# Five reorderings in a gather-convolution and mixture-of-experts kernel: who computes the edge terms, and in which order four engines take their work

## Chip, cores and metric

The kernel runs on one NeuronCore of a Trainium2 chip. The metric is the device time of one execution in microseconds, median of several runs. The time before is 1279.72 us, the median of 3 runs (1278.61 to 1281.19).

## What is computed

The reference is one transformer-like layer on x of shape (16, 512, 128), all in fp32:

```python
mod = (silu(c) @ wmod).reshape(16, 6, 1, 128)         # six rows of modulation per sample
h = layernorm(x) * (1 + ca) + sa
x = x + ga * gather_conv(h)                           # the first part
h = layernorm(x) * (1 + cb) + sb
x = x + gb * experts(h)                               # 8 experts, top 2, SiLU-gated, 128 -> 2*256 -> 128
return x

def gather_conv(x):                                   # 8 heads of 16 channels, 32 taps, 64 bins
    wave = (x @ wave_w.T + wave_b).reshape(B, L, 8, 2)
    freq = 1 + sigmoid(wave[..., 0]) * 15
    phase = tanh(wave[..., 1]) * freq
    offs = phase[..., None] + freq[..., None] * (arange(32) - 15.5)
    pos = clip(arange(L)[None, :, None, None] + offs, 0, L - 1)
    gathered = linear interpolation of x (by head) at pos
    kmat = (x @ kernel_w.T + kernel_b).reshape(B, L, 8, 64)
    bins = clip(floor((offs + 256) / 512 * 64), 0, 63)
    w = take_along_axis(kmat, bins, axis=3)
    return einsum('blhs,blhsd->blhd', w, gathered).reshape(B, L, 128) @ out_w.T
```

## The kernel before

Samples are taken two at a time, so there are 8 passes, `i` = 0 to 7. The 1024 tokens of a pass are 8 row groups `r` of 128 tokens; `R = 8 * i + r` counts them through (64 in all). A row group has 8 heads `h`, and a tile `T = 8 * R + h` is one head of one row group: 128 tokens by 512 source positions. So the main loop runs over T = 0 to 511. The gather is done without gathering: for each tile the kernel computes, for each token and source position, how many taps fall there, weighs it with the kernel bins, turns the result and multiplies it with differences of h.

One tile T goes through these steps (engine in brackets; the names are functions of the kernel):

- `gap_on(T)` [TensorE, L1016]: a 32-row matmul into PSUM bank T % 4. It waits until `weighted(T - 4)` has released the bank.
- `gap(T)` [ScalarE, L804]: a ReLU on that bank in place.
- `tile_on(T)` [TensorE, L1021] and `undone_on(T)` [TensorE, L1025]: two more 32-row matmuls that accumulate in it.
- `weighted(T)` [VectorE, L1337]: max and multiply from the bank to `aw[T % 4]`, one or two instructions a tile.
- `turn_tile(T)` [TensorE, L1031]: four 128x128 transposes of `aw` into one of two shared PSUM banks, `ps_t`.
- `tile_evicted(T)`: copies that bank to `att`, on ScalarE for even h (L812) and on VectorE for odd h (L1347).
- `weigh(R, g)` [TensorE, L1052]: 32 small matmuls for four heads, once their `att` are there.

The two `ps_t` banks are handed out in a fixed list, `ORDER`; each use waits for the eviction of the use two places before. TensorE goes by pairs of tiles: at each even h it issues the six 32-row matmuls (`tile_on` of T+2 and T+3, `undone_on` of both, `gap_on` of T+4 and T+5), then `turn_tile(T)`, what else h has, `turn_tile(T+1)`, and what else h+1 has. This stretch, from even h to the next even h, is called a block here. "What else" is `weigh(R-1, 1)` and `counts(R+1)` at h = 1, `bins(R+2)` and `turn_edges(R, 0)` at h = 3, `weigh(R, 0)` and `turn_edges(R, 1)` at h = 5, `weigh_edges` at h = 7, and in some row groups side work for the next or the last pass (`waves`, `scores`, `ranks`, `outputs`, and at h = 6 and 7 transposes of whole tiles: `h_turned`, `params_turned`, `steps_turned`, `h2_turned`).

The edge terms of row group R correct for bins that a tap interval crosses. TensorE counts (`counts`, L1004), ScalarE evicts the counts as integers to `en` (`counted`, L796, at h = 1 of the row group before), GpSimd computes `kr = (en - constant) * kd` in two instructions (`edge_terms`, L639 and L640; `kd` comes from its own `steps`, L630), SyncE stores `kr` to DRAM and loads it back shifted as `ka` (`edges_over`, L400), and TensorE turns it (`turn_edges`, L1038), after GpSimd has set one column (`ends`, L645).

`centred(which, i, r)` [ScalarE, L765] scales and shifts 128 columns of x for a layer norm; eight of them make a pass. Before the change one is issued at each h from h = 1 of r = 1 (first norm of the next pass) and from h = 1 of r = 2 (second norm of the last pass). GpSimd's `first_norm` and `second_norm` take them in halves of four. VectorE has between its tiles the statistics of both norms (`first_spread`, `second_spread`, `deviation`), the additions of `binned` (L1321) and `new_x` (L1354), and the routing (`scores`, `choices`, `masks`, `ranks_read`, `spotted`).

Each engine works its list in the order in which it is written, so an instruction that waits holds up all that is behind it on that engine. VectorE's list around the change is

```python
if T + 2 < NT:
    weighted(T + 2)
if h % 2:
    tile_evicted(T)
```

After the loop the routed rows go through the experts in a second stage (from about 900 us), which the change does not touch.

Of the kernel before, what the change touches and what calls it, by code (L numbers as in the profile page):

```python
# [4 lines left out]
B, L, C = 16, 512, 128  # L5
# [103 lines left out]
def build(nc, x, wave_wT, wave_b, kern_wT, kern_b, out_wT, w12T, w3T, gateT, cT, wmod,  # L109
# [23 lines left out]
    with ctx:  # L133
# [378 lines left out]
        def _(pool):  # L512
# [36 lines left out]
            def first_norm(i, half):  # L549

                pool.wait_ge(s_c1, RES * (i - 1) + RES // 2 * (half + 1))
                pool.wait_ge(s_m1, 32 * i)
                last = modulated(hx, mb1[:, 1, :], mb1[:, 0, :], half)
                if half:
                    last.then_inc(s_h, 1)

            def second_norm(i, half):

                pool.wait_ge(s_c2, RES * i + RES // 2 * (half + 1))
                last = modulated(hrow[:, 0, :, 0:C], mb[:, 4, :], mb[:, 3, :], half)  # L560
                if half:
                    last.then_inc(s_gc, 1)
# [69 lines left out]

            def edge_terms(R):

                pool.wait_ge(s_ev, EVICTION["count", R])
                pool.wait_ge(s_kd, R + 1)
                if R >= 2:
                    pool.wait_ge(s_est[R % 2], 32 * (R // 2))
                step(pool.tensor_scalar(kr[:, R % 2, :], en[:, R % 2, :], -TAPS / 2 * SCALE, None, ALU.add))  # L639
                pool.tensor_tensor(kr[:, R % 2, :], kr[:, R % 2, :], kd[:, R % 2, :], ALU.mult).then_inc(s_kr, 1)  # L640

            def ends(R):
# [21 lines left out]
            steps(0)  # L664
            edge_terms(0)
            steps(1)
            for i in range(PAIRS):
                last, more = i - 1, i + 1 < PAIRS
                for r in range(RES):
                    R = RES * i + r  # L670
                    ends(R)
                    if R + 1 < NR:
                        edge_terms(R + 1)
                    if r == 2 and more:
# [65 lines left out]
        def _(act):  # L740
# [11 lines left out]

            def centred(which, i, r):
                if r == 0:
                    act.wait_ge(s_in2 if which else s_in1, i + 1)
                    if which and i:
                        act.wait_ge(s_scat, 16 * TOP * RES * i)
                    elif which:
                        act.wait_ge(s_spare, 16 * SPARE)
                    else:  # L760
                        act.wait_ge(s_at, UNIT["ht", i - 1, 1] + 1)
                        act.wait_ge(s_hst, 32 * i)
                src = xo[:, r, :] if which else xc[:, i % 3, r * C:r * C + C].rearrange("p (h d) -> p h d", d=D)
                dst = hrow[:, 0, r, 0:C] if which else by_head(hx[:, r, :])
                act.activation(dst, src, ACT.Identity, bias=shift[:, which, r:r + 1], scale=rstd[:, which, r:r + 1]).then_inc(s_c2 if which else s_c1, 1)  # L765

# [72 lines left out]
            for T in range(NT):  # L839
# [14 lines left out]
                if i:  # L854
                    if 1 <= h + RES * (r - 2) <= RES:
                        centred(1, last, h + RES * (r - 2) - 1)
                    if r == 3 and h >= 6:
                        h2_turned(last, h - 6)
                    if (r, h) == (4, 5):
                        gap_tanh(last)  # L860
                if more:
                    if 1 <= h + RES * (r - 1) <= RES:
                        centred(0, i + 1, h + RES * (r - 1) - 1)
                    if r == 2 and h >= 6:
# [43 lines left out]
        def _(pe):  # L908
# [204 lines left out]
            for T in range(NT):  # L1113
                i, R, r, h = T // TILES, T // HEADS, T // HEADS % RES, T % HEADS
                last, more = i - 1, i + 1 < PAIRS
                if h % 2 == 0 and T + 2 < NT:
                    tile_on(T + 2)
                    tile_on(T + 3)
                    undone_on(T + 2)
                    undone_on(T + 3)  # L1120
                    if T + BANKS < NT:
                        gap_on(T + BANKS)
                        gap_on(T + BANKS + 1)
                turn_tile(T)
                if h == 1 and R:
# [13 lines left out]
                if i:  # L1139
                    if (r, h) == (0, 7):  # L1140
                        outputs(last, 1)
                    if r == 3 and h >= 6:
                        h2_turned(last, h - 6)
                    if (r, h) == (4, 1):
                        scores(last)
                    if (r, h) == (5, 1):
                        ranks(last)
                if more:
                    if r == 2 and h >= 6:
                        h_turned(i + 1, h - 6)  # L1150
                    if (r, h) == (3, 1):
                        waves(i + 1)
# [4 lines left out]
                    if r == 6 and h >= 6:  # L1157
                        steps_turned(i + 1, h - 6)
                if (r, h) == (6, 1):
                    outputs(i, 0)  # L1160
# [55 lines left out]
        def _(dve):  # L1216
# [124 lines left out]
            def tile_evicted(T):  # L1341
# [5 lines left out]
                nc.vector.tensor_copy(att[:, h, :], ps_t[UNIT["tile", T] % 2][:, :]).then_inc(s_dv, 1)  # L1347

            def new_x(i, n):

# [35 lines left out]
            binned(0)  # L1386
            binned(1)
            for T in range(2):
                weighted(T)
            for T in range(NT):  # L1390
                i, R, r, h = T // TILES, T // HEADS, T // HEADS % RES, T % HEADS
                last, more = i - 1, i + 1 < PAIRS
                if T + 2 < NT:
                    weighted(T + 2)
                if h % 2:
                    tile_evicted(T)
                if h == 5 and R + 2 < NR:
# [196 lines left out]
```

## Time and profile before

| | |
|---|---|
| median of 3 runs | 1279.72 us |
| time of the profiled execution | 1278.61 us |
| its span, first to last instruction | 1276.6 us |
| TensorE matmul busy | 1097.7 us (86%) |
| TensorE weight load busy | 723.3 us (57%) |
| VectorE busy | 799.3 us (63%) |
| ScalarE busy | 800.6 us (63%) |
| GpSimd busy | 761.0 us (60%) |
| main loop | about 40 to 903 us |

The median time is 1.1 us above the profiled execution, whose span is 2.0 us shorter than its own time. The busy shares are means over the main loop and the expert stage; in the loop all four engines are busier.

### The profile page before, as it was taken

To read this page: it belongs to the slowest core of one execution; us is meant where nothing else is said; L and a number is where in the kernel's file an instruction comes from. 1 tells how busy PE (TensorE), PEld (TensorE's weight loads), DVE (VectorE), ACT (ScalarE), POOL (GpSimd) and SP (SyncE) were. 2 spreads that over 40 slices of the span, in tenths; PEclk is the share of its full clock that TensorE was granted. 3 is DMA by queue.
4 is the path that set the end of the run, shared out by engine and by line. 5 is a ranking of instruction groups with operands and counts; after the bars stand their busy time and mean duration, and the time that the engine had idled before them with its cause. 6 is when DMAs were issued, how large, how long until landed. Compare 5 with 4: busy or idle time off the path is not lost.

```text
span 1276.6 us, 34960 instructions
## 1 busy us (share of the span) xinstructions
PE 1097.7 (86%) x11855; PEld 723.3 (57%) x11855; DVE 799.3 (63%) x2444; ACT 800.6 (63%) x1650; POOL 761.0 (60%) x966
## 2 busy tenths in 40 slices
PE   4799999999999999999999999999516999999930
PEld 2466666666666666666666666666414666555620
DVE  4467777686777778677687767767542333333336
ACT  2487786787678778767877876776303555555520
POOL 4465376588569668847856975765545455554520
PEclk7699999999999999999999999999857999999975
DMA  5656457457646646755665565554503622222247
GB/s 169 175 137 183 112 146 196 122 130 213 139 126 195 158 126 174 176 130 152 174 157 148 146 158 158 130 158 130 165 29 80 202 71 73 71 71 72 63 154 262
DMA packets 213180, 179.83 MB, mean 141 GB/s; under 512 B 147600, under 2 KB 183184, under 8 KB 212368
## 3 DMA queue, kind: packets, MB, share of 16 engines
q1 hardware_dynamic: 204336, 159.68, 46.9%
q0 software_dynamic: 8672, 17.92, 4.3%
q8 instruction: 101, 1.65, 0.5%
q14 instruction: 71, 0.58, 0.2%
HBM read 95.42 MB, written 82.12 MB: 139 GB/s over the span
## 4 chain that ended last, share of the span: by engine, by line
PE 62%; POOL 14%; issue 9%; DVE 8%; DMA 4%; ACT 2%; SPq 0%; DVEq 0%; POOLq 0%; ACTq 0%
PE ps L1031 13%; PE ps L1178 8%; PE ps L1052 7%; PE ps L1021 5%; PE ps L1193 4%; PE ps L977 4%; PE ps L1038 4%; POOL slot_scratch L592 3%; DVE aw L1337 3%; PE ps L1025 3%; PE ps L1062 2%; PE ps L1185 2%; PE ps L1074 2%; DMA att<-y_scratch 2%; ACT att L812 1%
## 5 line engine op out<-in xcount | busy, mean ns | idle before, releaser
L1337 DVE SCALAR_TENSOR_TENSOR aw<-ps,ks 128x64 f32<-128x64 f32 (+7 forms) x960 | 363.8, 433 | 222.5 <-PE ps L1025 174.1
L804 ACT ACTIVATE ps<-ps,f 128x512 f32<-128x512 f32 x512 | 342.7, 670 | 75.1 <-PE ps L1016 74.6
L1031 PE MATMUL ps<-ident,aw 128*128 128x128 f32 x2048 | 288.8, 282 | 18.8 <-ACT att L812 13.8
L1031 PEld LDWEIGHTS ps<-ident,aw 128*128 128x128 f32 x2048 | 220.8, 141 | 132.0 <-issue 116.0
L736 POOL DMA_INDIRECT y_scratch<-aw,idu x135 | 129.3, 958 | 129.2 <-ACT aw L896 127.9
L1347 DVE COPY att<-ps 128x512 f32<-128x512 f32 x256 | 174.2, 680 | 16.3 <-PE ps L1031 14.9
L812 ACT ACTIVATE att<-ps 128x512 f32<-128x512 f32 x256 | 152.3, 595 | 9.4 <-PE ps L1031 9.4
L592 POOL DMA_INDIRECT slot_scratch<-hrow,spotu x128 | 128.6, 1004 | 37.6 <-issue 33.1
L883 ACT ACTIVATE ee<-ps 128x256 f32<-128x256 f32 x135 | 51.9, 384 | 152.6 <-PE ps L1178 152.0
L1178 PE MATMUL ps<-kn,ee 128*128 x270 | 143.6, 614 | 0.1
L1486 DVE TENSOR_TENSOR aw<-ee,ps 128x256 f32<-128x256 f32 x135 | 56.8, 421 | 137.7 <-ACT ee L883 136.8
L1052 PE MATMUL ps<-att,dl 128*32 128x128 f32 x4096 | 139.8, 278 | 0.3 <-DVE att L1347 0.3
L819 ACT ACTIVATE att<-ps 128x512 f32<-128x512 f32 x128 | 76.6, 598 | 79.0 <-PE ps L1038 78.2
L639 POOL TENSOR_SCALAR kr<-en 128x504 f32<-128x504 int32 x64 | 94.6, 1478 | 52.4 <-ACT en L796 52.2
L1052 PEld LDWEIGHTS ps<-att,dl 128*32 128x32 f32 x4096 | 105.1, 110 | 22.2 <-issue 21.6
L1021 PE MATMUL ps<-cn,ptt 32*128 32x512 bf16 x512 | 113.3, 389 | 5.0 <-ACT ps L804 5.0
L1016 PE MATMUL ps<-cp,ptt 32*128 32x512 bf16 x512 | 105.8, 390 | 3.7 <-DVE aw L1337 3.6
L1025 PE MATMUL ps<-cn,ptt 32*128 32x512 bf16 x512 | 107.0, 379 | 0.0
L1038 PEld LDWEIGHTS ps<-ident,ka 128*128 128x128 f32 x512 | 57.6, 141 | 56.5 <-issue 37.4
L1038 PE MATMUL ps<-ident,ka 128*128 128x128 f32 x512 | 81.5, 282 | 7.1 <-POOL ka L645 6.0
L623 POOL COPY kn<-kn 128x256 f32<-128x256 f32 x64 | 25.5, 399 | 99.4 <-DVE kn L1321 98.7
L1172 PE MATMUL ps<-ident,dl 128*128 128x128 f32 x135 | 38.4, 285 | 54.0 <-DMA dl<-slot_scratch 32.6
(178 smaller groups left out, 1746.9 us busy)
## 6 DMA issues: line engine op xcount, KB each, us to landing
k_scratch<-kn SPq DMA_DIRECT2D x64, 512.0 KB, 5.2
ka<-e_scratch SPq DMA_DIRECT2D x64, 512.0 KB, 4.1
ks<-k_scratch SPq DMA_DIRECT2D x128, 130.0 KB
e_scratch<-kr SPq DMA_DIRECT2D x128, 126.0 KB
dl<-slot_scratch SPq DMA_DIRECT2D x135, 65.0 KB, 1.8
att<-y_scratch SPq DMA_DIRECT2D x16, 512.0 KB, 5.2
xc<-in_x SPq DMA_DIRECT2D x8, 512.0 KB, 6.4
h_scratch<-hx SPq DMA_DIRECT2D x16, 256.0 KB, 4.5
```

The costliest lines, as they stand in the source:

```text
L592: pool.indirect_dma_start(out=slots[:, :], out_offset=bass.IndirectOffsetOnAxis(ap=spotu[:, k * RES + r:k * RES + r + 1], axis=0), in_=hro ...
L736: pool.indirect_dma_start(out=yscr[:, :], out_offset=bass.IndirectOffsetOnAxis(ap=idu[:, s:s + 1], axis=0), in_=yrow[:, y, :], in_offset=N ...
L804: act.activation(ps_s[T % BANKS][:, :], ps_s[T % BANKS][:, :], ACT.Relu, scale=f27[:, i % 2, r, h:h + 1]).then_inc(s_e, 1)
L812: act.activation(att[:, h, :], ps_t[UNIT["tile", T] % 2][:, :], ACT.Copy).then_inc(s_ev, 1)
L1021: nc.tensor.matmul(ps_s[T % BANKS][:, :], params, cn[at, 0, :], start=False, stop=False, skip_group_check=True)
L1025: nc.tensor.matmul(ps_s[T % BANKS][:, :], params, cn[at, 1, :], start=False, stop=True, skip_group_check=True).then_inc(s_n, 1)
L1031: last = nc.tensor.transpose(bank[:, j * P:j * P + P], aw[:, T % RING, j * P:j * P + P], ident[:, :])
L1038: last = nc.tensor.transpose(bank[:, k * P:k * P + P], ka[:, R % 2, QUAD * g + k, :], ident[:, :])
L1052: last = nc.tensor.matmul(ps_y[ROWS * k:ROWS * k + ROWS, g * P:g * P + P], dl[:, R // RES % 2, j, h, :], att[:, h, j * P:j * P + P], start ...
L1178: nc.tensor.matmul(ps_h[j % 2][:, :], xT[:, j % 2, :], w12[:, bass.ds(experts[j % 8] * (2 * FF), 2 * FF)], start=True, stop=True).then_inc ...
L1337: ins = nc.vector.scalar_tensor_tensor(dst[:, a:b, :], src[:, a:b, :], -TAPS * SCALE, rows(ks[:, R % 2, h, o:o + 1], [[0, b - a], [1, HP]] ...
L1347: nc.vector.tensor_copy(att[:, h, :], ps_t[UNIT["tile", T] % 2][:, :]).then_inc(s_dv, 1)
```

## The change

Five things. (1) `edge_terms` leaves GpSimd and becomes one instruction of VectorE, at h = 2 for the next row group. (2) On VectorE `tile_evicted(T)` stands ahead of `weighted(T + 2)` at odd h. (3) On TensorE the two `gap_on` stand ahead of the two `undone_on`. (4) On TensorE `outputs`, `scores`, `ranks` and `waves` move from an odd h to the even h before it. (5) On ScalarE the eight `centred` of a norm come as two groups of four, at h = 1 and h = 3; GpSimd's waits count groups instead of instructions.

```diff
@@ first_norm, second_norm (GpSimd)
-                pool.wait_ge(s_c1, RES * (i - 1) + RES // 2 * (half + 1))
+                pool.wait_ge(s_c1, 2 * i - 1 + half)
...
-                pool.wait_ge(s_c2, RES * i + RES // 2 * (half + 1))
+                pool.wait_ge(s_c2, 2 * i + half + 1)
@@ edge_terms leaves GpSimd, where it came after ends(R) for R + 1
-            def edge_terms(R):
-
-                pool.wait_ge(s_ev, EVICTION["count", R])
-                pool.wait_ge(s_kd, R + 1)
-                if R >= 2:
-                    pool.wait_ge(s_est[R % 2], 32 * (R // 2))
-                step(pool.tensor_scalar(kr[:, R % 2, :], en[:, R % 2, :], -TAPS / 2 * SCALE, None, ALU.add))
-                pool.tensor_tensor(kr[:, R % 2, :], kr[:, R % 2, :], kd[:, R % 2, :], ALU.mult).then_inc(s_kr, 1)
...
-                    if R + 1 < NR:
-                        edge_terms(R + 1)
@@ centred (ScalarE)
-            def centred(which, i, r):
-                if r == 0:
+            def centred(which, i, half):
+                if half == 0:
...
-                src = xo[:, r, :] if which else xc[:, i % 3, r * C:r * C + C].rearrange("p (h d) -> p h d", d=D)
-                dst = hrow[:, 0, r, 0:C] if which else by_head(hx[:, r, :])
-                act.activation(dst, src, ACT.Identity, bias=shift[:, which, r:r + 1], scale=rstd[:, which, r:r + 1]).then_inc(s_c2 if which else s_c1, 1)
+                for r in range(4 * half, 4 * half + 4):
+                    src = xo[:, r, :] if which else xc[:, i % 3, r * C:r * C + C].rearrange("p (h d) -> p h d", d=D)
+                    dst = hrow[:, 0, r, 0:C] if which else by_head(hx[:, r, :])
+                    last = act.activation(dst, src, ACT.Identity, bias=shift[:, which, r:r + 1], scale=rstd[:, which, r:r + 1])
+                last.then_inc(s_c2 if which else s_c1, 1)
...
-                    if 1 <= h + RES * (r - 2) <= RES:
-                        centred(1, last, h + RES * (r - 2) - 1)
+                    if (r, h) in ((2, 1), (2, 3)):
+                        centred(1, last, h // 2)
...
-                    if 1 <= h + RES * (r - 1) <= RES:
-                        centred(0, i + 1, h + RES * (r - 1) - 1)
+                    if (r, h) in ((1, 1), (1, 3)):
+                        centred(0, i + 1, h // 2)
@@ the loop of TensorE
                     tile_on(T + 2)
                     tile_on(T + 3)
-                    undone_on(T + 2)
-                    undone_on(T + 3)
                     if T + BANKS < NT:
                         gap_on(T + BANKS)
                         gap_on(T + BANKS + 1)
+                    undone_on(T + 2)
+                    undone_on(T + 3)
                 turn_tile(T)
...
-                    if (r, h) == (0, 7):
+                    if (r, h) == (0, 6):
                         outputs(last, 1)
...
-                    if (r, h) == (4, 1):
+                    if (r, h) == (4, 0):
                         scores(last)
-                    if (r, h) == (5, 1):
+                    if (r, h) == (5, 0):
                         ranks(last)
...
-                    if (r, h) == (3, 1):
+                    if (r, h) == (3, 0):
                         waves(i + 1)
...
-                if (r, h) == (6, 1):
+                if (r, h) == (6, 0):
                     outputs(i, 0)
@@ VectorE
+            def edge_terms(R):
+
+                dve.wait_ge(s_ev, EVICTION["count", R])
+                dve.wait_ge(s_kd, R + 1)
+                if R >= 2:
+                    dve.wait_ge(s_est[R % 2], 32 * (R // 2))
+                nc.vector.scalar_tensor_tensor(kr[:, R % 2, :], en[:, R % 2, :], -TAPS / 2 * SCALE, kd[:, R % 2, :], ALU.add, ALU.mult).then_inc(s_kr, 1)
...
+            edge_terms(0)
             for T in range(2):
                 weighted(T)
             for T in range(NT):
                 i, R, r, h = T // TILES, T // HEADS, T // HEADS % RES, T % HEADS
                 last, more = i - 1, i + 1 < PAIRS
+                if h % 2:
+                    tile_evicted(T)
                 if T + 2 < NT:
                     weighted(T + 2)
-                if h % 2:
-                    tile_evicted(T)
+                if h == 2 and R + 1 < NR:
+                    edge_terms(R + 1)
```

## Rows read from the trace of the kernel before

**Rows 1.** The page: busy time of each engine, and the granted clock by slices.

```profile
PE 1097.7 (86%) x11855; PEld 723.3 (57%) x11855; DVE 799.3 (63%) x2444; ACT 800.6 (63%) x1650; POOL 761.0 (60%) x966
...
PEclk7699999999999999999999999999857999999975
```

**Rows 2.** A stretch: busy us of PE, PEld, DVE, ACT, POOL; clock; DMA share, GB/s.

```profile
500.00:600.00 100.00, 95.76 (x1227) 63.98 (x1221) 74.33 (x216) 76.05 (x144) 70.62 (x90) 1.00 0.59 157
```

**Rows 3.** TensorE's waits from 100 to 900 us: total, times, longest.

```profile
PE ps L1031 <- ACT att L812: 13.4, 27, 0.6
...
PE ps L1016 <- DVE aw L1337: 2.1, 8, 0.6
```

**Rows 4.** Timeline (start, length, what) of row group 7, pass 4.

```profile
576.65 0.38 PE L1025 MATMUL ps<-cn,ptt 32*128 32x512 bf16 x2
...
579.33 0.39 PE L1016 MATMUL ps<-cp,ptt 32*128 32x512 bf16 x2
...
579.54 0.38 PE L1025 MATMUL ps<-cn,ptt 32*128 32x512 bf16 x2
...
579.85 1.09 PE L1031 MATMUL ps<-ident,aw 128*128 128x128 f32 x8
579.95 1.42 DVE L1337 SCALAR_TENSOR_TENSOR aw<-ps,ks 128x448 f32<-128x448 f32 x4 [0.88 <-PE ps L1025]
580.02 0.66 ACT L804 ACTIVATE ps<-ps,f 128x512 f32<-128x512 f32 x1
...
581.29 0.68 DVE L1347 COPY att<-ps 128x512 f32<-128x512 f32 x1
...
582.40 0.38 PE L1025 MATMUL ps<-cn,ptt 32*128 32x512 bf16 x2
...
585.56 0.38 PE L1025 MATMUL ps<-cn,ptt 32*128 32x512 bf16 x2
...
587.83 0.38 PE L1025 MATMUL ps<-cn,ptt 32*128 32x512 bf16 x1
```

**Rows 5.** Timeline where VectorE's eviction waited for the transposes of TensorE.

```profile
574.67 0.63 PE L1031 MATMUL ps<-ident,aw 128*128 128x128 f32 x4 [0.40 <-ACT att L812]
...
575.33 0.69 DVE L1347 COPY att<-ps 128x512 f32<-128x512 f32 x1 [0.58 <-PE ps L1031]
```

**Rows 6.** Timeline of row group 4, h = 4 and 5: VectorE around `choices`.

```profile
540.80 0.75 DVE L1337 SCALAR_TENSOR_TENSOR aw<-ps,ks 128x256 f32<-128x256 f32 x2 [0.25 <-PE ps L1025]
...
542.78 0.75 DVE L1337 SCALAR_TENSOR_TENSOR aw<-ps,ks 128x256 f32<-128x256 f32 x2
```

**Rows 7.** TensorE's `gap_on` behind the second of these.

```profile
543.59 0.39 PE L1016 MATMUL ps<-cp,ptt 32*128 32x512 bf16 x1
```

**Rows 8.** Timeline: four statistics of a norm on VectorE (row group 7, h = 5).

```profile
585.34 0.86 DVE L1232 BATCH_NORM_STATS2 stats<-xo 128x6 f32<-128x128 f32 x4
```

**Rows 9.** The instructions that write `kr`: min/median/max ns, first and last start.

```profile
L639 POOL TENSOR_SCALAR kr<-en x64: 1471/1476/1491, 34.4 to 888.5; 128x504 f32<-128x504 int32 x64
L640 POOL TENSOR_TENSOR kr<-kr,kd x64: 1249/1258/1277, 35.9 to 890.1; 128x504 f32<-128x504 f32 x64
```

**Rows 10.** Timeline: `weighted` as one instruction of 512 columns, in row group 0.

```profile
588.25 0.69 DVE L1337 SCALAR_TENSOR_TENSOR aw<-ps,ks 128x512 f32<-128x512 f32 x1
```

**Rows 11.** Timeline of row group 1, pass 4: ScalarE near its start, TensorE.

```profile
492.10 0.38 PE L1025 MATMUL ps<-cn,ptt 32*128 32x512 bf16 x2
...
495.36 0.61 ACT L765 ACTIVATE hx<-xc,shift,rstd 128x128 f32<-128x128 f32 x1
495.76 0.70 ACT L804 ACTIVATE ps<-ps,f 128x512 f32<-128x512 f32 x1
...
497.12 0.63 PE L1038 MATMUL ps<-ident,ka 128*128 128x128 f32 x4
...
504.44 0.39 PE L1025 MATMUL ps<-cn,ptt 32*128 32x512 bf16 x1
```

**Rows 12.** Timeline of the start of the loop: eight transposes while the clock was low.

```profile
53.92 1.97 PE L1031 MATMUL ps<-ident,aw 128*128 128x128 f32 x8
```

More of the change, by code:

```diff
@@ L664, in _ @@
             steps(0)
-            edge_terms(0)
             steps(1)
```

## Prediction, made before the run

> **What bounds the kernel now.** I read the page first, then the busy times by stretches, then TensorE's waits, then the timeline block by block. The page shows TensorE busy for 86% of the span and the others near 60% [rows 1]. In the loop it is tighter: in 100 us TensorE is busy for 95.76, at the full granted clock, and the other three for 70 to 76 [rows 2]. TensorE's waits in 800 us of loop are small: 13.4 us for ScalarE's evictions, 2.1 us for VectorE's `weighted` before a `gap_on` [rows 3]. So TensorE sets the pace, and little can be won by easing another engine. What decides is whether a chain through another engine grows longer than TensorE's own work in a block.
>
> The blocks can be measured, from one `undone_on` to the next. In row group 7, which has no side work on TensorE, they are 579.54 - 576.65 = 2.89 us (h = 0), 2.86 (h = 2), 3.16 (h = 4) and 2.27 (h = 6), 11.18 together [rows 4]. The last one is short, as it has only 16 small matmuls beside its transposes. In the block from 579.54 VectorE starts its two `weighted` at 579.95, ends them 1.42 us later, starts the eviction at 581.29, and is done at 581.97 (2.43 after `undone_on`), while the next block comes at 2.86. The reader is to see that VectorE works during the transposes, and that it has slack of some 0.4 to 1 us only because both `weighted` come before the eviction.
>
> **The change, part by part.**
>
> *VectorE's order* (part 2). This is the main cost. `gap_on(T+5)` of a block waits for `weighted(T+1)`. Before, that had long been done. Now `tile_evicted(T-1)` stands ahead of it, and that one waits for the last transpose of the block before. Everything behind `gap_on(T+5)` on TensorE waits too: now both `undone_on`, and all transposes of the block. So each block gets a chain, counted from its `undone_on`: transposes end at 0.31 + 1.09 = 1.40 [rows 4]; the eviction starts 0.03 to 0.04 after such an end (575.30 to 575.33 [rows 5]), so at 1.44; back to back it takes 0.60 until the next instruction starts and `weighted` then ends 0.75 later (two instructions, 0.67 between the starts of successive ones, 542.78 and its 0.75 [rows 4, 6]), so at 2.79; TensorE's `gap_on` starts 543.59 - 543.53 = 0.06 after such an end [rows 6, 7]. Sum: 2.85 us, with the next `undone_on` beside it. Blocks of 2.86, 2.89 and 3.16 us hide this. The block at h = 6 does not: 2.27 becomes 2.85, +0.58. It stands bare in r = 7, and also in r = 0, where `outputs` now lies between its transposes and lengthens the chain as much as the block. In r = 3 to 6 extra transposes make that block 3.5 to 3.9 long, and the chain is 3.87, since one of them is inside it; that adds 0.1 to 0.35. Per pass 2 x 0.58 here, the rest under the third term.
>
> *Edge terms* (part 1). GpSimd loses 64 x (1.48 + 1.26) = 175 us [rows 9]. TensorE hardly waits for it, so I credit nothing. What hid it was GpSimd's own idle time; on VectorE that cover is gone. The trace has no such instruction of VectorE. The nearest row is `weighted` on 512 columns, the same operation with a scalar and a tensor operand, 0.69 us [rows 10], of which about 0.60 is felt in a row of instructions. From below it could be two thirds of that, from above GpSimd's 2.74 for the pair [rows 9]; I take 0.60, as it is the same engine and operation. It stands between `weighted(T+2)`, which ends its turn at 0.41 + 0.67 = 1.08, and the eviction due at 1.44. So the eviction slips to 1.68, the chain is 3.09, and the block at h = 2 grows from 2.86 to 3.09: +0.24, in six row groups of a pass (the other two are hidden under ScalarE, below) 1.4 us. Its waits should be met: the counts are evicted at h = 1, `kd` a row group earlier. The stores and loads of `kr` on SyncE's queue start some us sooner, which removes a late `ks` (about 0.2 us a pass), nothing more.
>
> *Other work of VectorE on the chain.* Any instruction at an even h now delays the eviction by its length less 0.36, as the edge terms do. `choices` takes (542.78 - 540.80) - 0.67 = 1.31 us [rows 6]: its block goes from 3.16 to about 3.8. The rest is read in the same way from its own rows: `scores`, with 0.93 and the edge terms, makes the block at h = 2 about 4.0 instead of 3.2. `deviation` (0.76) and the four statistics before it (0.86 each time [rows 8]) add 0.9 in r = 0 beyond the edge term; the statistics at (7, 5) add 0.36; `ranks_read` and `spotted` about 0.35; the blocks at h = 6 of r = 3 to 6 about 0.5, less 0.2 for a stall in r = 0 that goes. Together about 2.9 us a pass.
>
> So the VectorE terms are 1.16 + 1.4 + 2.9 = 5.5 us a pass, 44 us over 8 passes.
>
> *Bursts on ScalarE* (part 5). In row group 1 the pace is already ScalarE's: four blocks take 504.44 - 492.10 = 12.34 us [rows 11] against 11.18 bare [rows 4]. A `centred` occupies it for 0.40 us (495.36 to 495.76 [rows 11]), four of them 1.6, or up to 4 x 0.61 = 2.4 if they do not overlap. They now stand ahead of the ReLU and eviction of h = 2, on which `turn_edges` at h = 3 waits for its bank. Count from the row group's first `undone_on`: the counts are evicted and the burst starts at 3.26 (495.36 [rows 11]), it lasts to 4.86, ReLU to 5.5, eviction to 6.05; `turn_edges` could have gone at 5.02 (497.12 [rows 11]). That is a stall of about 1.0; the second burst costs 1.1 more in the same way, and the chain of h = 6 is 2.85. The row group takes about 14.0, +1.65, and the one with the second norm about +1.5. These are for 7 passes each: 7 x 3.15 = 22 us.
>
> *TensorE's order* (part 3). In the trace `gap_on` starts at 579.33 and `undone_on` at 579.54, though it is issued after it [rows 4]: matmuls on different 32-row strips run beside each other, and only the second use of a strip is later. The swap gives the same six starts. The ReLU starts at 580.02, 0.10 after the `undone_on` ends; it could start 0.2 sooner if it is released by the matmul before it. That helps only where ScalarE idles, so I credit nothing, at most 0.2 x 4 x 14 row groups = 11 us less.
>
> The Trainium skill (TensorE: Matmul & The Clock Gate, Part 3 on packing small matmuls, "The mechanism") says that matmuls are monotone in program order, in start and in end. The starts above disagree and the ReLU's release agrees. By that rule the swap would let `gap_on` start 0.2 us earlier, and the sum would be some us lower, not another sign.
>
> *Side work of TensorE* (part 4). `waves`, `scores`, `ranks` and `outputs` lie between two transposes instead of after them. TensorE does the same work; the chain gets longer by the same amount as the block. Nothing, within 0.1 us each.
>
> Sum: 1278.6 (the profiled execution's time) + 44 + 22 = 1344.6 us. The median of the runs stands 1.1 above that execution; I forecast 1345.
>
> **Rivals.**
>
> (a) *Only ScalarE's bursts cost.* If the eviction does not wait for the last transpose as I read it, or `gap_on(T+5)` blocks nothing, the VectorE terms vanish: 1279 + 22 = 1301. For it: blocks of 2.86 are so near 2.85 that an error of 0.1 decides them. Against it: VectorE and TensorE are both written to wait there, and the 2.27 block cannot hold 2.85.
>
> (b) *Bursts absorbed*, as four banks lie between ReLU and use: 1279 + 44 = 1323. Against it: the shared `ps_t` banks are only two.
>
> (c) *Faster.* The place is row groups 1 and 2, where TensorE waits for ScalarE now: 12.34 instead of 11.18, and a little less in r = 2, about 2.1 us a pass, 15 us in all. If the burst is over before TensorE needs the eviction, and earlier `gap_on` feeds ScalarE sooner, with the VectorE chain inside the block, this comes back: about 1268. It decides from the point where the chain is under 2.27 and the burst under the slack of 0.6 (5.02 against 6.05 less 1.6). Neither is near.
>
> (d) *The clock falls.* TensorE's idle stretches grow to 1 us. At the start of the loop, after a stall of 4 us, the clock was at its lower level and eight transposes took 1.97 instead of 1.09 us [rows 4, 12]. If a tenth of the loop ran so, some 60 us would come on top: 1400. No stretch of the loop with waits below 1 us shows a lower clock [rows 1, 2].
>
> **How the numbers follow.** The forecast (VectorE chain and bursts, 1320 to 1372) 0.70; (b) 0.07; (a) 0.10; (c) 0.05; no net change, gains cancelling costs, 0.03; (d) 0.05. An error of 0.05 us in the chain is 13 us over 256 blocks, an edge term of 0.4 or 1.0 us -10 or +20 us, bursts without overlap +10 us. The range takes in these and (a) and (b): 1300 to 1374. Within 0.2% (about what a measurement of this kernel can tell from no change) I put 0.03, faster 0.05, slower 0.92.
>
> **What would show it.** The last block of row group 7 grows from 2.27 to 2.85 us or more, with the 0.36 of the statistics about 3.2. TensorE's waits for `weighted` before `gap_on` rise from 2 us to 30 or more; `tile_evicted` on VectorE waits for the transposes in most blocks. The edge term on VectorE takes 0.6 to 0.7 us. Row group 1 takes about 14 us, with TensorE waiting about 1 us twice for ScalarE's eviction before `turn_edges`. TensorE's busy share falls from 86% to about 82%. The expert stage stays. I am wrong if evictions still start with VectorE busy and the bare block stays near 2.3.

## The result, and the profile after

The changed kernel takes 1356.08 us (median of 4 runs, 1352.61 to 1356.72), the kernel before 1280.45 beside it. The ratio is 1.0583, with a 95% interval of 1.0555 to 1.061: 5.8% slower. Forecast were 1345 us and a range of 1300 to 1374.

The profiled execution took 1353.92 us, against 1278.61 before: 75.3 more. From the first `undone_on` of the loop's steady order to the last, 75 us of this lie in the main loop (it ended at 903.6, now at 978.6); the expert stage is as long as it was. The page of the changed kernel, for rows 1:

```profile
PE 1113.7 (82%) x11855; PEld 732.3 (54%) x11855; DVE 853.9 (63%) x2508; ACT 797.2 (59%) x1650; POOL 589.0 (44%) x838
...
L1337 DVE COPY att<-ps 128x512 f32<-128x512 f32 x256 | 175.6, 686 | 116.5 <-PE ps L1021 115.3
...
L1006 PE MATMUL ps<-cp,ptt 32*128 32x512 bf16 x512 | 151.6, 390 | 30.7 <-DVE aw L1327 27.2
```

The page of the kernel before has this for the eviction:

```profile
L1347 DVE COPY att<-ps 128x512 f32<-128x512 f32 x256 | 174.2, 680 | 16.3 <-PE ps L1031 14.9
```

TensorE's busy share fell to 82%, GpSimd's to 44%. VectorE's eviction (L1337 in the new numbering; it was L1347) now waits 115.3 us in all for TensorE's transposes, where it waited 14.9, and `gap_on` (L1006) 27.2 us for `weighted`. In the middle of the loop TensorE is busy for 89.95 of 100 us, where it was 95.76 [rows 2]:

```profile
500.00:600.00 100.00, 89.95 (x1095) 59.09 (x1098) 74.74 (x220) 69.70 (x135) 49.42 (x75) 0.98 0.55 147
```

TensorE's waits in the loop (total us, times, longest), for rows 3:

```profile
PE ps L1028 <- ACT att L802: 25.5, 26, 1.1
PE ps L1006 <- DVE aw L1327: 22.2, 51, 1.4
PE ps L1021 <- ACT att L802: 14.6, 34, 0.6
PE ps L967 <- DVE xo L1352: 7.1, 7, 1.0
PE ps L967 <- DVE cell L1359: 5.6, 7, 1.1
PE ps L967 <- DVE cell L1277: 4.8, 7, 0.7
PE ps L967 <- DVE wv L1295: 3.7, 6, 0.6
```

The first row is `turn_edges` waiting for ScalarE's eviction (forecast), the second the VectorE chain (forecast, at 30 us or more; it is 22.2). The last four are `bins` (L967): it wants the side bank, which VectorE has not read yet, 21.2 us together, and the prediction has no such term. In the kernel before, `bins` (L977 there) waited 2.9 us, all of it behind `new_x`.

The timeline of row group 7 in pass 4, for rows 4. Here the chain can be read off:

```profile
624.60 0.38 PE L1015 MATMUL ps<-cn,ptt 32*128 32x512 bf16 x2
...
627.69 0.39 PE L1015 MATMUL ps<-cn,ptt 32*128 32x512 bf16 x2
...
630.85 0.38 PE L1015 MATMUL ps<-cn,ptt 32*128 32x512 bf16 x2
631.00 0.86 DVE L1222 BATCH_NORM_STATS2 stats<-xo 128x6 f32<-128x128 f32 x4
631.16 1.09 PE L1021 MATMUL ps<-ident,aw 128*128 128x128 f32 x8
631.90 0.69 DVE L1327 SCALAR_TENSOR_TENSOR aw<-ps,ks 128x512 f32<-128x512 f32 x1
632.50 0.68 DVE L1337 COPY att<-ps 128x512 f32<-128x512 f32 x1
633.10 0.68 DVE L1327 SCALAR_TENSOR_TENSOR aw<-ps,ks 128x512 f32<-128x512 f32 x1
633.84 0.39 PE L1006 MATMUL ps<-cp,ptt 32*128 32x512 bf16 x1 [0.39 <-DVE aw L1327]
```

The block from 630.85 lasts until 633.84: 2.99 us, where it was 2.27; about 3.2 was forecast for it. VectorE's `weighted`, eviction and `weighted` follow each other with no gap, and `gap_on` starts 0.06 us after the last one ends (633.78). In row group 1, where this block has neither VectorE's statistics nor extra transposes, it takes 2.85 us, which is the number of the sum. The block at h = 2, which has the edge terms, takes 627.69 - 624.60 = 3.09 us, where it was 2.86.

Block by block in the two profiled executions, the 75 us by row group (all passes): r = 0: +5.2, r = 1: +13.9, r = 2: +9.0, r = 3: +7.3, r = 4: +21.9, r = 5: +0.2, r = 6: +7.0, r = 7: +6.8, and the loop starts 3.6 later (a first block of the loop that is 2.2 and a second that is 1.4 shorter are in r = 0).

### The profile page after: what moved, and what is told of

Same layout as the page of the kernel before. It is cut to its first block and busy times, and to the rows that moved or that the text cites. A ratio compares the mean times of both kernels' runs of the same rounds, so it can differ in the third digit from the quotient of the medians.

```text
span 1351.8 us, 34896 instructions
## 1 busy us (share of the span) xinstructions
PE 1113.7 (82%) x11855; PEld 732.3 (54%) x11855; DVE 853.9 (63%) x2508; ACT 797.2 (59%) x1650; POOL 589.0 (44%) x838
## 3 DMA queue, kind: packets, MB, share of 16 engines
q8 instruction: 101, 1.65, 0.5%
## 5 line engine op out<-in xcount | busy, mean ns | idle before, releaser
L1327 DVE SCALAR_TENSOR_TENSOR aw<-ps,ks 128x64 f32<-128x64 f32 (+7 forms) x960 | 379.5, 434 | 137.8 <-PE ps L1015 99.8
L794 ACT ACTIVATE ps<-ps,f 128x512 f32<-128x512 f32 x512 | 338.3, 661 | 31.4 <-PE ps L1006 31.4
L1021 PE MATMUL ps<-ident,aw 128*128 128x128 f32 x2048 | 297.4, 283 | 15.3 <-ACT att L802 14.9
L1337 DVE COPY att<-ps 128x512 f32<-128x512 f32 x256 | 175.6, 686 | 116.5 <-PE ps L1021 115.3
L1006 PE MATMUL ps<-cp,ptt 32*128 32x512 bf16 x512 | 151.6, 390 | 30.7 <-DVE aw L1327 27.2
L592 POOL DMA_INDIRECT slot_scratch<-hrow,spotu x128 | 127.8, 999 | 41.4 <-issue 32.5
L1042 PE MATMUL ps<-att,dl 128*32 128x128 f32 x4096 | 142.6, 281 | 0.3 <-DVE att L1337 0.3
L809 ACT ACTIVATE att<-ps 128x512 f32<-128x512 f32 x128 | 76.5, 598 | 108.2 <-PE ps L1028 108.2
L1042 PEld LDWEIGHTS ps<-att,dl 128*32 128x32 f32 x4096 | 106.9, 112 | 22.9 <-issue 21.1
L1011 PE MATMUL ps<-cn,ptt 32*128 32x512 bf16 x512 | 106.6, 389 | 0.7 <-ACT ps L794 0.7
L1015 PE MATMUL ps<-cn,ptt 32*128 32x512 bf16 x512 | 99.3, 383 | 0.0
L967 PE MATMUL ps<-kw,ht 128*128 128x512 f32 x128 | 71.3, 640 | 23.0 <-DVE xo L1352 7.1
L786 ACT ACTIVATE en<-ps 128x504 int32<-128x504 f32 x64 | 37.8, 591 | 87.6 <-PE ps L994 87.4
```

What stands on the lines that cost most here:

```text
L592: pool.indirect_dma_start(out=slots[:, :], out_offset=bass.IndirectOffsetOnAxis(ap=spotu[:, k * RES + r:k * RES + r + 1], axis=0), in_=hro ...
L794: act.activation(ps_s[T % BANKS][:, :], ps_s[T % BANKS][:, :], ACT.Relu, scale=f27[:, i % 2, r, h:h + 1]).then_inc(s_e, 1)
L1006: nc.tensor.matmul(ps_s[T % BANKS][:, :], params, cp[at, :], start=True, stop=True).then_inc(s_p, 1)
L1011: nc.tensor.matmul(ps_s[T % BANKS][:, :], params, cn[at, 0, :], start=False, stop=False, skip_group_check=True)
L1021: last = nc.tensor.transpose(bank[:, j * P:j * P + P], aw[:, T % RING, j * P:j * P + P], ident[:, :])
L1042: last = nc.tensor.matmul(ps_y[ROWS * k:ROWS * k + ROWS, g * P:g * P + P], dl[:, R // RES % 2, j, h, :], att[:, h, j * P:j * P + P], start ...
```

## Experiments

Each kernel ran beside the kernel before on one chip; "before" was 1279.8 to 1281.6 in these comparisons.

### One part alone: order, bursts, edge terms, TensorE's order

**VectorE's order alone** (`order_only`):

```diff
+                if h % 2:
+                    tile_evicted(T)
                 if T + 2 < NT:
                     weighted(T + 2)
-                if h % 2:
-                    tile_evicted(T)
```

> The kernel before with VectorE's order alone changed: tile_evicted(T) ahead of weighted(T + 2). If the chain eviction, weighted, gap_on (2.85 us from undone_on) is the cost, the last block of row group 7 goes from 2.27 to 2.85 to 3.0 us, blocks with choices and masks grow by 0.5 to 0.7, blocks that were 2.86 stay; about 3.1 us a pass, 1305 us in all (+20 to +30). Rival: the two reorderings of VectorE and TensorE cost only together, as gap_on must stand ahead of undone_on for VectorE to be starved; then this one alone gives 1280, and blocks stay as they were.

Measured: 1300.64 us, ratio 1.0166 (1.0128 to 1.0204). So the order costs by itself, about 20 us (16 to 26 by the interval; the profiled execution is the fastest of the kernel's, 1292.74). But the last block of row group 7 kept its 2.26 us; the delay comes one place later. These are TensorE and VectorE there:

```profile
594.57 0.38 PE L1025 MATMUL ps<-cn,ptt 32*128 32x512 bf16 x2
...
596.22 0.68 DVE L1347 COPY att<-ps 128x512 f32<-128x512 f32 x1
596.82 1.28 DVE L1337 SCALAR_TENSOR_TENSOR aw<-ps,ks 128x512 f32<-128x512 f32 x2
596.83 0.39 PE L1025 MATMUL ps<-cn,ptt 32*128 32x512 bf16 x1
596.84 0.39 PE L1016 MATMUL ps<-cp,ptt 32*128 32x512 bf16 x1
597.05 0.37 PE L1025 MATMUL ps<-cn,ptt 32*128 32x512 bf16 x1
597.56 0.39 PE L1016 MATMUL ps<-cp,ptt 32*128 32x512 bf16 x1
597.87 1.09 PE L1031 MATMUL ps<-ident,aw 128*128 128x128 f32 x8
```

`undone_on` goes at 596.83 without waiting, but the second `gap_on` waits for `weighted` until 597.56, and the transposes behind it start 1.04 us after `undone_on` instead of 0.31. The next block is 0.51 longer. My marker (from `undone_on` to `undone_on`) moved the cost to the neighbour; the chain is the same.

**Both reorderings** (`order_gap`): the diff above and that of `gap_only` below.

> The kernel before with both reorderings: tile_evicted ahead of weighted on VectorE, gap_on ahead of undone_on on TensorE. Alone, the first gave 1300.64 and the second 1282.75. If the chain needs gap_on ahead of undone_on to hold up the next weighted as well, the last block of row group 7 now reads 2.85 or more (it stayed 2.26 with either alone) and the pair costs more than the sum of 20 + 2: 1308 to 1318. Rival: the costs add, 1300 to 1304.

Measured: 1301.59 us, ratio 1.017 (1.0125 to 1.0215). The block of row group 7 reads 2.99 now, but the time is that of the order alone within the intervals. As far as these runs can tell, TensorE's order only decides in which block the wait is seen. The costs add; my stronger version fell.

**TensorE's order alone** (`gap_only`):

```diff
-                    undone_on(T + 2)
-                    undone_on(T + 3)
                     if T + BANKS < NT:
                         gap_on(T + BANKS)
                         gap_on(T + BANKS + 1)
+                    undone_on(T + 2)
+                    undone_on(T + 3)
```

> The kernel before with gap_on ahead of undone_on on TensorE, nothing else. By the trace of before the six small matmuls start at the same moments either way, and the time is 1280 within 2 us. Rival: gap_on reports 0.2 us sooner to ScalarE, which shortens the blocks where TensorE waits for ScalarE (h = 0 of row groups 0 and 2 by 0.2 each, row group 1 by up to 0.4): 3 to 8 us faster, 1272 to 1277.

Measured: 1282.75 us, ratio 1.0004 (0.9991 to 1.0017). No change, as in the prediction.

**The bursts alone** (`burst_only`), with the new `centred` and GpSimd's waits as in the change:

```diff
-                    if 1 <= h + RES * (r - 2) <= RES:
-                        centred(1, last, h + RES * (r - 2) - 1)
+                    if (r, h) in ((2, 1), (2, 3)):
+                        centred(1, last, h // 2)
...
-                    if 1 <= h + RES * (r - 1) <= RES:
-                        centred(0, i + 1, h + RES * (r - 1) - 1)
+                    if (r, h) in ((1, 1), (1, 3)):
+                        centred(0, i + 1, h // 2)
```

> The kernel before with the eight centred of a norm in two groups of four, nothing else. If the burst holds up ScalarE's eviction at h = 2 and h = 4, turn_edges waits twice in row groups 1 and 2, by 0.8 to 1.1 us each time, about 3 us a pass for 7 passes: 1301 us (+15 to +26). Rival: in the changed kernel those waits are VectorE's chain seen through ScalarE; then row groups 1 and 2 keep 12.3 and 13.5 us here and the time stays within 3 us of 1280.

Measured: 1297.67 us, ratio 1.0124 (1.0101 to 1.0146): +17 us. `turn_edges` waits for ScalarE's eviction 27 times (TensorE's waits: total, times, longest):

```profile
PE ps L1040 <- ACT att L814: 27.4, 27, 1.1
```

The two blocks of row group 1 grow by 1.01 and 0.96 us (means over seven passes) and the last one gives back 0.77, as the row group was slow there before. In the changed kernel it cannot give that back, as the chain holds the block at 2.85.

**The edge terms alone** (`edge_only`): one VectorE instruction at h = 2, as in the change, in place of GpSimd's two; VectorE's order stays.

```diff
@@ GpSimd
-                    if R + 1 < NR:
-                        edge_terms(R + 1)
@@ VectorE
                 if h % 2:
                     tile_evicted(T)
+                if h == 2 and R + 1 < NR:
+                    edge_terms(R + 1)
```

> The kernel before with the edge terms on VectorE at h = 2, nothing else. VectorE still takes both weighted ahead of the eviction, so the chain to gap_on is 0.41 + 0.67 + 0.60 + 0.75 + 0.06 = 2.5 us and hides in 2.86. By my prediction, in which the instruction costs only as a part of the chain, this gives 1279 to 1281. Rival, from the changed kernel's waits: what VectorE reads from the shared side bank at h = 2 (waves, scores, ranks_read, new_x) now comes 0.6 us later, and bins at h = 3 waits for that bank; then the blocks at h = 2 of row groups 3 to 6 grow by 0.6 each, about 2.4 us a pass, 1297 us.

Measured: 1314.98 us, ratio 1.0253 (1.023 to 1.0276): +34 us, more than either theory gave and more than any other part. The timeline of row group 3, pass 4:

```profile
543.91 2.09 POOL L615 TENSOR_TENSOR dt<-ht 128x896 f32<-128x896 f32 x1
...
544.18 0.76 DVE L1325 SCALAR_TENSOR_TENSOR aw<-ps,ks 128x192 f32<-128x192 f32 x2 [2.57 <-PE ps L1013]
544.86 1.68 DVE L1343 SCALAR_TENSOR_TENSOR kr<-en,kd 128x504 f32<-128x504 int32 x1
546.46 0.28 DVE L1293 TENSOR_TENSOR wv<-ps,wbias 128x128 f32<-128x128 f32 x1
...
546.79 2.07 PE L965 MATMUL ps<-kw,ht 128*128 128x512 f32 x2 [1.62 <-DVE wv L1293]
...
549.65 0.61 PE L1009 MATMUL ps<-cn,ptt 32*128 32x512 bf16 x2
```

Three things add up. (i) VectorE reads the side bank (`waves`, L1293) only behind the edge terms, and `bins` (L965) waits for that. In row groups 5 and 6 this is the whole effect, 0.6 us a block. (ii) The edge-term instruction takes 1.68 us instead of 0.67, while GpSimd's `h_steps` (L615) runs: it ends at 546.54, 0.54 us after GpSimd's instruction. This happens in the six passes that have `h_steps` there, and the block takes 4.74 us in four of them, where it was 3.14. (iii) In the other two (pass 4 is one) TensorE's granted clock fell to the lower level, 0.50, at about the end of its 1.62 us of idle time; `bins` took 2.07 instead of 1.13 us and the small matmuls 0.61 instead of 0.39, and the block 6.1 and 6.3 us. In row group 4 the block at h = 2 takes 3.8 to 4.1 us in three passes, where it was 3.20, and 5.3 to 5.6 in the four in which the clock fell. So the clock fell six times in this loop, each time in a block where `bins` waited, and has some 10 of the profiled execution's added microseconds.

### Where the edge terms stand

**Edge terms at h = 3** (`edge_late`), behind everything that VectorE reads from the side bank:

```diff
-                if h == 2 and R + 1 < NR:
-                    edge_terms(R + 1)
...
                 if (r, h) == (6, 2):
                     new_x(i, 0)
+                if h == 3 and R + 1 < NR:
+                    edge_terms(R + 1)
```

> The kernel before with the edge terms on VectorE, but at the end of h = 3, behind all that VectorE reads from the side bank at h = 2. At h = 2 the same instruction cost 34 us. If that was the late reading of the side bank (0.6 us in each of four row groups), the clock that fell after such waits, and a collision with GpSimd's h_steps in row group 3, nearly all of it goes: 1279 to 1287. Rival: VectorE's 64 x 0.67 us or the handing over between engines costs by itself, wherever it stands: 1300 or more.

Measured: 1286.65 us, ratio 1.0051 (1.0033 to 1.0068). Of the 34 us 28 go with the place. What is left lies mainly in two blocks a pass: at h = 2 of row group 2 (3.99 us in most passes against 3.2 to 3.7), where `turn_edges` waits for GpSimd, and at h = 6 of row group 4 (4.12 against 3.86).

**The same in the changed kernel** (`after_edge_late`), with the diff above:

> The changed kernel with the edge terms moved from h = 2 to the end of h = 3 on VectorE. If they cost 0.24 us on the chain in six row groups of a pass, as I predicted, and the side bank's lateness on top (0.4 to 0.6 in four), the blocks at h = 2 fall back to 2.9 to 3.2 and the whole to 1328 to 1340. Rival: only the chain's 0.24 is theirs: 1342 to 1348. Neither: 1356.

Measured: 1333.63 us, ratio to before 1.0411 (1.038 to 1.0442): 22 us less than the changed kernel. `bins` waits as little as before:

```profile
PE ps L967 <- DVE xo L1352: 2.9, 7, 0.4
```

The blocks at h = 2 of row groups 3, 5 and 6 fall by about 0.6 each, that of row group 4 by 0.3 to 1.0, that of row group 7 by 0.22 (the chain's share alone).

### Side work, and the bursts in the changed kernel

**Side work one h earlier, alone** (`side_only`), and in the same way `scores`, `ranks`, `waves` and `outputs(i, 0)`:

```diff
-                    if (r, h) == (0, 7):
+                    if (r, h) == (0, 6):
                         outputs(last, 1)
```

> The kernel before with outputs, scores, ranks and waves one h earlier on TensorE, nothing else. By my prediction it costs nothing: 1279 to 1283. Rival: the small matmuls of scores, now between two transposes, let the clock fall in row group 4, as it did in four of the passes of the changed kernel, at about 1.4 us each: 1284 to 1290.

Measured: 1285.34 us, ratio 1.004 (1.0024 to 1.0055). It costs 4.6 us (3.1 to 7.0 by the interval), but not by the clock, which stayed at its upper level through the loop. The five blocks concerned grow by 0.04 to 0.15 us each, about 3 us in all. My reading is that TensorE changes twice more between kinds of work in each; no run tests that.

**The changed kernel without the bursts** (`after_no_burst`), the diff of `burst_only` taken back:

> The changed kernel with centred spread over the heads again, as before; the other four parts stay. If the bursts cost there what they cost alone (17 us), 1339. If VectorE's chain hides part of them (the last block of a row group cannot give back below 2.85 what the burst took before it, so the burst's own cost is larger, not smaller), 1334 to 1338. Rival: both wait for the same things and overlap: 1345 or more.

Measured: 1342.5 us, ratio to before 1.0492 (1.0469 to 1.0514): 14 us less than the changed kernel, where the bursts alone cost 17. So 1334 to 1338 was wrong. By row groups the profiled executions show more. Row groups 1 and 2 give back 10.4 and 5.8 us, 16 together (in row group 1 more than the 8.4 of the bursts alone, as I had expected, in row group 2 less than the 10.1). But the block at h = 2 of row group 3 grows from 3.74 to 4.64 us, 5.8 in all. The edge terms and GpSimd's `h_steps` in the changed kernel, pass 4:

```profile
559.85 2.09 POOL L615 TENSOR_TENSOR dt<-ht 128x896 f32<-128x896 f32 x1
...
563.48 0.67 DVE L1345 SCALAR_TENSOR_TENSOR kr<-en,kd 128x504 f32<-128x504 int32 x1
```

and without the bursts:

```profile
555.93 2.08 POOL L615 TENSOR_TENSOR dt<-ht 128x896 f32<-128x896 f32 x1
...
556.97 1.57 DVE L1343 SCALAR_TENSOR_TENSOR kr<-en,kd 128x504 f32<-128x504 int32 x1
```

`h_steps` starts 3.6 us ahead of the edge terms with the bursts and is over when they start; it starts 1.05 us ahead without them, as GpSimd then waits for the single `centred` of the second norm (1.8 us a pass), and the two meet as in `edge_only`. This is so in all six passes. The bursts cost TensorE two waits and spare it this collision.

### A version that might beat both

TensorE's waits for ScalarE in row groups 1 and 2 were what a faster version could take back.

**Wider spread** (`spread`):

```diff
+FIRST = [(1, 1), (1, 3), (1, 4), (1, 5), (1, 7), (2, 0), (2, 1), (2, 3)]
+SECOND = [(2, 4), (2, 5), (2, 6), (2, 7), (3, 0), (3, 0), (3, 1), (3, 1)]
...
-                    if 1 <= h + RES * (r - 1) <= RES:
-                        centred(0, i + 1, h + RES * (r - 1) - 1)
+                    for n in [n for n, at in enumerate(FIRST) if at == (r, h)]:
+                        centred(0, i + 1, n)
```

In the same way `SECOND` places the second norm's, and GpSimd's second half of that norm moves to row group 3.

> The kernel before with the sixteen centred of a pass spread wider than before: at most one in the blocks with other ScalarE evictions, none elsewhere twice, and the second norm's last four in row group 3, whose waves give TensorE 1.7 us of other work; GpSimd's second half of the second norm moves to row group 3. If TensorE's waits for ScalarE in row groups 1 and 2 are recoverable (12.34 and 13.5 us against 11.2 and 12.8), 5 to 12 us come back: 1268 to 1276. Rival: ScalarE's total work in these row groups sets them, not its place, or GpSimd's later second norm holds up h2_turned: 1279 or more.

Measured: 1280.67 us, ratio 1.001 (0.9997 to 1.0023): no change. Row group 1 gave back 0.65 us a pass, row group 2 lost 0.5, as `turn_edges` waited for GpSimd's `ends`, which stood behind `first_norm`:

```profile
508.42 0.66 PE L1041 MATMUL ps<-ident,ka 128*128 128x128 f32 x4 [0.61 <-POOL ka L647]
```

**With `first_norm` behind `ends`** (`spread_ends`):

```diff
                     if r == 2 and more:
+                        first_norm(i + 1, 0)
                         first_norm(i + 1, 1)
...
-                    if r == 1 and more:
-                        first_norm(i + 1, 0)
```

> The kernel with the wider spread, and on GpSimd the first half of the first norm taken behind ends(R) and the edge terms of row group 2 instead of ahead of them. In the wider spread row group 1 gave back 0.65 us a pass, and row group 2 lost 0.5, as ends(R) stood on GpSimd behind 2.5 us of first_norm and turn_edges waited for it (GpSimd's ka, 0.61 us). If that wait is the one that ate the gain, the blocks at h = 2 of row group 2 fall to 3.0 or less, and 5 to 9 us come back in all: 1271 to 1276. Rival: the first norm is then late for h_turned at h = 6 and takes the gain there: 1279 to 1281.

Measured: 1298.05 us, ratio 1.0141 (1.0116 to 1.0167). The block at h = 2 fell to 2.91 in most passes as hoped, but `h_turned` now waits for the norm, and the block at h = 6 went from 4.03 to between 5.2 and 8.2 us (6.06 in pass 4). Over 7 it took where the granted clock fell to 0.50 in it as well, in four passes. The rival was right, and its price was larger than I had put it. TensorE's wait for it over the loop:

```profile
PE ps L957 <- POOL hx L549: 14.3, 6, 2.7
```

**With the edge terms on VectorE at h = 3 besides** (`spread_edge_late`, the edits of `spread_ends` and `edge_late` together), which frees GpSimd for 2.7 us just there:

> The kernel before with the wider spread of centred, first_norm behind ends(R) in row group 2, and the edge terms on VectorE at the end of h = 3. Without the edge terms GpSimd is 2.7 us earlier with first_norm, so the 2.04 us that h_turned waited in the last kernel should go, while row group 1 keeps its 0.65 and the blocks at h = 2 of row group 2 stay below 3: 1271 to 1277. Rival: VectorE's collisions with GpSimd and its fuller blocks (0.2 to 0.3 at h = 6 of row groups 0 and 4) eat it: 1279 to 1284.

Measured: 1279.03 us, ratio 0.9987 (0.9973 to 1.0001). The 19 us of the last kernel are gone, but nothing is gained that this measurement can tell from no change. No version here beats the kernel before beyond its interval.

## Why the prediction was right, and where it was not

**The bound, and the sign.** TensorE set the pace, three engines could get ahead of it, and the chains were the cost. Right; rivals (a), (b) and (c) are out: the order costs without the bursts and the bursts without the order.

**VectorE's chain.** Its length, 2.85 us, was measured to the hundredth, and the 3.09 with the edge terms as well. Its sum was too high. The two reorderings cost 21 us; of the 44 us of the VectorE terms 11 (1.4 a pass) were the edge terms', which leaves 33 for it. The chain alone is often hidden by blocks with extra transposes, and what a block gains beyond 2.85 it gives back in the next (row group 5 is unchanged in the sum, where I had added 0.9 a pass: its block at h = 0 falls by 0.86, the other two that change grow by 0.6 and 0.3). In r = 0, the 0.58 needed `outputs` between the transposes: without that move the block stays at 4.11 to 4.12.

**The edge terms.** This is the step that failed. I priced the instruction at 0.60 us, of which all but 0.24 a block would be hidden: 11 us. Alone it costs 34, of which 28 go when it stands at h = 3; in the changed kernel the same move gives back 22. The duration was near (0.67 where nothing disturbs it). What I left out is who else waits on VectorE at that place: the side bank is read behind it, and `bins` on TensorE is behind that reading. The prediction named what is queued behind the eviction but not this. At h = 3 the same instruction costs 6 us alone.

**The bursts.** Row groups 1 and 2 were forecast at +1.65 and +1.5 us a pass, 22 together; they grew by 13.9 + 9.0 = 22.9 over the passes. The stall before `turn_edges`, forecast at 1.0 and 1.1 us, was 0.78 and 1.13 (pass 4):

```profile
531.90 1.76 ACT L754 ACTIVATE hx<-xc,shift,rstd 128x128 f32<-128x128 f32 x4
...
534.08 0.58 ACT L802 ACTIVATE att<-ps 128x512 f32<-128x512 f32 x1
```

```profile
534.80 0.63 PE L1028 MATMUL ps<-ident,ka 128*128 128x128 f32 x4 [0.78 <-ACT att L802]
...
539.13 0.63 PE L1028 MATMUL ps<-ident,ka 128*128 128x128 f32 x4 [1.13 <-ACT att L802]
```

The four take 1.55 us until the ReLU behind them starts (533.45); I had taken 1.6. But that 22 and 22.9 agree is in part luck: alone the bursts cost 17, and without them these two row groups give back 16, so the other 7 are the chain and the edge terms, for which the forecast had little there.

**TensorE's order**: nothing, right. **Side work**: forecast nothing within 0.1 us each; it is 4.6 alone, so this term was a miss too, a small one.

**The clock** (rival (d)) was given 0.05 as the whole story. It came in small: in pass 4, row group 4, behind `scores`, 32 small matmuls took 1.94 us where they take 1.08. The stretches before and in it (column after the five busy times is the granted clock):

```profile
572.00:576.00 4.00, 3.94 (x44) 3.08 (x37) 1.93 (x5) 2.30 (x4) 3.45 (x8) 1.00 0.97 235
576.00:580.00 4.00, 4.00 (x47) 2.15 (x46) 1.57 (x4) 1.18 (x2) 3.31 (x5) 0.57 0.77 141
```

It fell four times in the changed kernel's loop after the start, at 1.2 to 1.5 us in each of the three in row group 4. That is about 4 us of the 75; the fourth, in row group 5 of the last pass, has its like in the trace of before:

```profile
873.00:876.40 3.40, 3.40 (x50) 2.18 (x49) 1.10 (x3) 1.39 (x3) 0.25 (x1) 0.50 0.47 96
```

TensorE had waited 0.57 and 0.28 us shortly ahead of it. So the prediction's sentence that no stretch of the loop with waits below 1 us shows a lower clock was wrong: a slice of the page [rows 1] is 32 us wide, and its digit 9 did not show this one.

The parts add up: 20.8 (both reorderings) + 16.9 (bursts) + 34.2 (edge terms) + 4.6 (side work) = 76.5, against 75.6 for the whole. That the sum fits so well is partly luck. Two parts cost less in company: the bursts 14 us instead of 17, and the place of the edge terms (h = 2 against h = 3) 22 instead of 28. The collision with `h_steps` is the main reason for both: alone, the block at h = 2 of row group 3 has 13.4 us of the edge terms' cost, in the changed kernel 4.4, because the bursts bring `h_steps` forward; some 3 of the 9 between them are the clock's. On the other side `outputs` at (0, 6) costs 0.15 us a block alone and 0.85 with the chain, 5 us more in all. The clock is on neither side: it fell in the loop of the edge terms alone too, and in the one of both reorderings twice. The changed kernel with the edge terms left on GpSimd was not run, so the balance is not closed. That the forecast came within 11 us of the whole owes something to a chain that was too dear and edge terms that were too cheap.

## What to carry to other kernels

When an instruction is put into an engine's list, write down everything that is read or freed behind it there, and ask for each who waits for it: the chain that I had computed had the length computed, and the wait that I had not looked for made the dearest part. An engine at 63% busy may have no room at a given place; one place further the same work cost 6 us instead of 34. What a part costs also depends on what it happens to meet on another engine, and another part can move that: here the bursts hid a collision. And when the order of an early and a late request is swapped, measure the shortest block of the loop: it is the one without slack, and the mean does not show it.

## What was not expected of the hardware

A VectorE instruction with two inputs in SBUF (`kr<-en,kd`, 504 columns) took 0.67 us alone and up to 1.69 us beside a GpSimd tensor instruction in `edge_only`, where that hit 13 of 64, and up to 2.22 in `spread_edge_late`. `weighted`, whose large input is in PSUM, did not stretch in the same place (0.76 for a pair at 544.18). The Trainium skill (GPSIMD Engine Reference, "Specifications") says that VectorE instructions with two SBUF inputs contend with GpSimd for shared SBUF interfaces; the trace agrees. The VectorE instruction, which started second, waited for GpSimd's; the GpSimd instruction behind that (L617) took 0.85 us beside it, where it takes 0.41 in the changed kernel. In `edge_only` and the changed kernel GpSimd's scattering DMA issues (L592), where they overlapped the edge terms, did not stretch them (0.67 us); in the runs with the edge terms at h = 3 they took up to 0.76 beside one.

Of the matmuls on separate 32-row strips, the trace of before had `gap_on` start ahead of an `undone_on` issued before it [rows 4]. With the issue order swapped (`gap_only`) the time is the same within its interval of -0.1 to +0.2%. By the Trainium skill's rule of program order (TensorE: Matmul & The Clock Gate, Part 3) it should have been some us lower; no run here shows that gain.
